# Spreading the field copies, moving the DNN product into the next body, turning rows ahead of the keys

**Profile.** How to read it: one execution, slowest core, us unless ns; L and a number is a source line. 1 busy time by engine, 2 the same in 40 slices (tenths; PEclk the granted TensorE clock), 3 DMA queues, 4 the chain that set the end, 5 groups by cost and what they waited for, 6 DMA issues and landing times.

```text
span 1256.9 us, 62260 instructions
## 1 busy us (share of the span) xinstructions
PE 1179.4 (94%) x26847; PEld 1063.1 (85%) x26847; DVE 894.5 (71%) x1629; ACT 890.6 (71%) x1459; POOL 396.6 (32%) x424
## 2 busy tenths in 40 slices
PE   3689999999999999999999999999999999999986
PEld 2588888888888888888888888888888888888974
DVE  2357777777777777777777777777777777777863
ACT  2467777777777777777777777777777777777753
POOL 4623323322332332333243233323323323332000
PEclk9799999999999999999999999999999999999997
DMA  2211211211121121122112112111211211221110
GB/s 65 58 43 53 60 43 49 56 46 50 50 54 42 50 56 44 51 54 52 44 50 56 41 51 56 50 47 50 54 42 50 58 44 49 54 50 46 25 28 10
DMA packets 42685, 60.64 MB, mean 48 GB/s; under 512 B 18432, under 2 KB 20120, under 8 KB 42652
## 3 DMA queue, kind: packets, MB, share of 16 engines
q1 hardware_dynamic: 30364, 34.96, 11.3%
q0 software_dynamic: 12288, 25.19, 7.5%
HBM read 26.53 MB, written 0.01 MB: 21 GB/s over the span
## 4 chain that ended last, share of the span: by engine, by line
PE 80%; DVE 7%; ACT 6%; issue 4%; DMA 1%; SPq 0%; POOL 0%; ACTq 0%; DVEq 0%; POOLq 0%
PE keys_ps L425 25%; PE values_ps L445 15%; PE scores_ps L381 15%; PE out_ps L367 8%; PE out_ps L360 6%; ACT keys L618 3%; PE out_ps L460 3%; PE values_ps L405 3%; DVE row_max L712 3%; DVE centred L717 3%; ACT values L594 2%; PE out_ps L399 2%; PE values_ps L417 2%; DMA blocks<-probsT 1%; SPq L291 0%
## 5 line engine op out<-in xcount | busy, mean ns | idle before, releaser
L322 POOL DMA_INDIRECT rows<-in_L_rec_emb_table_dram,ids_now x384 | 387.3, 1009 | 688.9 <-PE out_ps L460 589.2
L618 ACT COPY keys<-keys_ps 128x768 f32<-128x768 f32 x384 | 306.8, 799 | 146.2 <-PE keys_ps L425 137.7
L445 PE MATMUL values_ps<-wv_sb,input 128*128 128x128 f32 x2048 | 277.5, 279 | 18.5 <-ACT values L594 18.3
L445 PEld LDWEIGHTS values_ps<-wv_sb,input 128*128 128x128 f32 x2048 | 262.1, 192 | 37.4 <-ACT values L594 36.8
L712 DVE TENSOR_REDUCE row_max<-scores_ps 128x16 f32<-128x384 f32 x192 | 106.7, 556 | 206.7 <-PE scores_ps L381 206.7
L425 PE MATMUL keys_ps<-high,mT_high 128*128 128x384 f32 x768 | 235.5, 388 | 13.8 <-DVE low L742 13.8
L425 PE MATMUL keys_ps<-low,mT_high 128*128 128x384 f32 x768 | 198.1, 340 | 0.1
L425 PE MATMUL keys_ps<-high,mT_low 128*128 128x384 f32 x768 | 198.0, 339 | 0.0
L742 DVE TENSOR_TENSOR low<-input,high 128x768 fp32r<-128x768 f32 x192 | 178.5, 930 | 6.0 <-ACT high L585 6.0
L594 ACT COPY values<-values_ps 128x512 f32<-128x512 f32 x256 | 150.5, 588 | 44.9 <-PE values_ps L445 33.1
L630 ACT ACTIVATE probs<-centred 128x384 f32<-128x384 f32 x192 | 101.0, 526 | 106.4 <-DVE centred L717 102.4
(11 more groups left out here) (91 smaller groups left out, 1081.9 us busy)
## 6 DMA issues: line engine op xcount, KB each, us to landing
blocks<-probsT SPq DMA_DIRECT2D x512, 64.0 KB, 2.0
rows<-in_L_rec_emb_table_dram,ids_now POOLq DMA_INDIRECT x384, 2.5
w_sb<-in_L_rec_W_dram SPq DMA_DIRECT2D x1, 384.0 KB
x_int<-in_r_x_dram SPq DMA_DIRECT2D x1, 192.0 KB, 2.5
wq_sb<-in_L_rec_Wq_dram SPq DMA_DIRECT2D x1, 192.0 KB
wk_sb<-in_L_rec_Wk_dram SPq DMA_DIRECT2D x1, 192.0 KB
wv_sb<-in_L_rec_Wv_dram SPq DMA_DIRECT2D x1, 192.0 KB
cst<-consts_dram SPq DMA_DIRECT2D x1, 145.5 KB, 3.0
```

Of the source, the lines that this page charges most:

```text
L322: nc.gpsimd.indirect_dma_start(out=rows[:, s * GPS + k, :], out_offset=None, in_=emb_table, in_offset=bass.IndirectOffsetOnAxis(ap=ids_now ...
L445: last = nc.tensor.matmul(values_ps[:, (jt % TV) * E:(jt % TV + 1) * E], inputs[lay][:, p, jt * QB:(jt + 1) * QB, :].rearrange("p b f -> p ...
L618: nc.scalar.copy(keys[:, h, :, :].rearrange("p b f -> p (b f)").rearrange("p (c n) -> p c n", c=2), keys_ps[:, h, :, 0:HALF]).then_inc(key ...
```

**Old kernel.**

| what | value |
|---|---|
| median of 3 runs | 1257.03 us (1255.36 to 1261.22) |
| the profiled execution's own time | 1258.75 us |
| its span | 1256.9 us |
| PE (TensorE matmul) busy | 1179.4 us, 94% of the span |
| PEld (TensorE weight load) busy | 1063.1 us, 85% |
| DVE (VectorE) busy | 894.5 us, 71% |
| ACT (ScalarE) busy | 890.6 us, 71% |
| POOL (GpSimd) busy | 396.6 us, 32% |
| chain that ended last, by engine | PE 80%, DVE 7%, ACT 6%, issue 4%, DMA 1% |

**Reference program.**

```python
B, F, E, H, dh = 2048, 24, 128, 2, 64      # samples, fields, embedding, heads, head width
e = emb_table[x + OFFSETS]                  # 24 rows of 128 floats for each sample
att = e
for l in range(3):
    Q = (att @ Wq[l]).reshape(B, F, H, dh)
    K = (att @ Wk[l]).reshape(B, F, H, dh)
    V = (att @ Wv[l]).reshape(B, F, H, dh)
    scores = jnp.einsum('bfhd,bghd->bhfg', Q, K)
    probs = jax.nn.softmax(scores, axis=-1)
    att = jnp.einsum('bhfg,bghd->bfhd', probs, V).reshape(B, F, E) + att
att_out = att.reshape(B, F * E) @ final_w
h = jax.nn.relu(e.reshape(B, F * E) @ W1 + b1)
h = jax.nn.relu(h @ W2 + b2)
return jax.nn.sigmoid(att_out + jax.nn.sigmoid(h @ W3 + b3))
```

**Modification.** A pass's field copies (`copy_fields`, two sets) ran together in the step after their rows were turned. Now one runs at the end of step k % 3 = 1 and one at the end of step k % 3 = 2. The DNN product of a body moves from its step 5 to step 0 of the next body, between the residual and the mark products, which are now two functions. In last-layer steps the rows are turned ahead of the keys, and both heads' keys follow each other. ScalarE copies the first head's keys ahead of the exponentials where k % 3 = 1, copies the marks behind the exponentials, and copies the turned rows ahead of the keys. The number of filler instructions ahead of TensorE's program, which shifts where the code lies in memory, goes from 96 to 189.

```diff
@@ -59,7 +59,7 @@
 
 
     HALVES = (0,)
-    PAGE_FILL = 96
+    PAGE_FILL = 189
 
     x_rows = x.rearrange("b f -> (b f)").rearrange("(c n p) -> n c p", c=NG // P, p=P)
     w1_v = W1.rearrange("(f e) h -> e f h", f=F)
@@ -249,6 +249,10 @@
         def next_step(i, k):
             return (i, k + 1) if k + 1 < NP else (i + 1, 0)
 
+        def dnn_there(i):
+
+            return not isinstance(i, int) or 1 <= i <= NI
+
         def turns(i, k):
 
             return [] if k % L or isinstance(i, int) and i >= NI else [NSET // 2 * (k // L) + s for s in range(2)]
@@ -345,12 +349,11 @@
                 if earlier:
                     pe.wait_ge(att_done[at(earlier[1])[0]], count(*earlier))
 
-                if k % L == 1:
-                    i0, k0 = back(i, k + 2, 0)
-                    if turns(i0, k0):
-                        pe.wait_ge(e_copied, i0 * NSET + turns(i0, k0)[-1] + 1)
-                    if there(i0, k0):
-                        pe.wait_ge(marks_copied, count(i0, k0) * 2)
+                i0, k0 = back(i, k + (2 if k % L == 1 else 1), 0)
+                if turns(i0, k0):
+                    pe.wait_ge(e_copied, i0 * NSET + turns(i0, k0)[-1] + 1)
+                if there(i0, k0):
+                    pe.wait_ge(marks_copied, count(i0, k0) * 2)
                 pe.sem_inc(out_free, 1)
                 for jt in range(JT):
                     if lay in HALVES:
@@ -384,13 +387,11 @@
                         inputs[lay][:, p, m, :], keys[:, :, m, :], start=True, stop=True)
                 last.then_inc(scores_done[lay], 1)
 
-            def mark_products(i, k):
+            def residual_products(i, k):
 
                 lay, p = at(k)
                 i1, k1 = back(i - 1, k + 1, 0)
                 pe.wait_ge(att_done[LASTL - 1], count(i1, k1))
-                earlier = full_before(i, k)
-                pe.wait_ge(values_copied[at(earlier[1])[0]], count(*earlier) * 2)
                 done = full_before(*back(i, k, 2))
                 pe.wait_ge(att_done[at(done[1])[0]], count(*done))
                 by_quad = inputs[lay][:, p, :, 0:F].rearrange("p (j q) f -> p q j f", q=QB)
@@ -400,6 +401,16 @@
                             residual_ps[q * Q:(q + 1) * Q, c, :], mark_w[:, H, :],
                             by_quad[:, q, c * (JT // 2):(c + 1) * (JT // 2), :], start=True, stop=True)
                 last.then_inc(marks_done, 1)
+
+            def mark_products(i, k):
+
+                lay, p = at(k)
+                if k == 0 and dnn_there(i):
+                    pe.wait_ge(dnn_copied, i)
+                else:
+                    earlier = full_before(i, k)
+                    pe.wait_ge(values_copied[at(earlier[1])[0]], count(*earlier) * 2)
+                by_quad = inputs[lay][:, p, :, 0:F].rearrange("p (j q) f -> p q j f", q=QB)
                 for h in range(H):
                     for q in range(QB):
                         last = nc.tensor.matmul(
@@ -408,8 +419,9 @@
                 last.then_inc(marks_done, 1)
 
             def dnn_product(i):
-                pe.wait_ge(fields_done, i * NSET + NSET)
-                earlier = full_before(i, NP - 1)
+
+                pe.wait_ge(fields_done, i * NSET)
+                earlier = full_before(i, 0)
                 pe.wait_ge(values_copied[at(earlier[1])[0]], count(*earlier) * 2)
                 for m in range(FM):
                     for q in range(QB):
@@ -431,13 +443,11 @@
                 lay, p = at(k)
                 if part:
                     pe.wait_ge(values_copied[lay], count(i, k) * 2 - 1)
-                elif k == NP - 1:
-                    pe.wait_ge(dnn_copied, i + 1)
-                elif k % L == 1:
-                    i0, k0 = back(i, k, 1)
-                    if there(i0, k0):
-                        pe.wait_ge(marks_copied, count(i0, k0) * 2)
+                elif k % L == 1 and there(*back(i, k, 1)):
+                    pe.wait_ge(marks_copied, count(*back(i, k, 1)) * 2)
                 else:
+                    if k == 1 and dnn_there(i):
+                        pe.wait_ge(dnn_copied, i)
                     earlier = full_before(i, k)
                     if earlier:
                         pe.wait_ge(values_copied[at(earlier[1])[0]], count(*earlier) * 2)
@@ -470,17 +480,18 @@
                 if there(i1, k1):
                     scores(i1, k1)
                 if lay == LASTL and there(i, k):
+                    residual_products(i, k)
+                if k == 0 and dnn_there(i):
+                    dnn_product(i)
+                if lay == LASTL and there(i, k):
                     mark_products(i, k)
-                if k == NP - 1 and there(i, k):
-                    dnn_product(i)
+                if turns(i, k):
+                    turn_rows(i, k)
                 if k % L == 2 and there(i3, k3):
                     out_product(i3, k3)
                 if there(i, k):
                     pe.wait_ge(low_done[lay], count(i, k))
                     keys_product(i, k, 0)
-                if turns(i, k):
-                    turn_rows(i, k)
-                if there(i, k):
                     if lay != LASTL:
                         values_product(i, k, 0)
                     keys_product(i, k, 1)
@@ -629,13 +640,15 @@
                         act.wait_ge(probs_turned[at(k2)[0]], count(i2, k2))
                 nc.scalar.activation(probs[:, k % 2, 0:G, 0:F], centred[:], ACT.Exp).then_inc(exp_done[lay], 1)
 
-            def copy_marks(i, k):
+            def copy_residual(i, k):
                 i3, k3 = back(i, k, L)
                 act.wait_ge(marks_done, count(i, k) * 2 - 1)
                 if there(i3, k3):
                     act.wait_ge(marked_done, count(i3, k3))
                 nc.scalar.copy(marks[:, G:GM, :].rearrange("p (c j) f -> p c (j f)", c=2),
                                residual_ps).then_inc(marks_copied, 1)
+
+            def copy_marks(i, k):
                 act.wait_ge(marks_done, count(i, k) * 2)
                 nc.scalar.copy(marks[:, 0:G, :].rearrange("p g f -> p (g f)"), marks_ps).then_inc(marks_copied, 1)
 
@@ -648,24 +661,28 @@
                 if there(i2, k2):
                     high_part(i2, k2)
                 if lay == LASTL and there(i, k):
-                    copy_marks(i, k)
-                if k == NP - 1 and there(i, k):
-                    act.wait_ge(dnn_done, i + 1)
-                    nc.scalar.copy(h1_part[:, bass.ds(i * GS, GS)], dnn_ps).then_inc(dnn_copied, 1)
-                if turns(*back(i, k, 1)):
-                    i0, k0 = back(i, k, 1)
-                    for s in turns(i0, k0):
-                        copy_fields(i0, s)
+                    copy_residual(i, k)
+                if k == 0 and dnn_there(i):
+                    act.wait_ge(dnn_done, i)
+                    nc.scalar.copy(h1_part[:, bass.ds(i * GS - GS, GS)], dnn_ps).then_inc(dnn_copied, 1)
+
+                if k % L == 1 and there(i, k):
+                    copy_keys(i, k, 0)
                 if there(i1, k1):
                     exponentials(i1, k1)
-                if there(i, k):
-                    copy_keys(i, k, 0)
+                if lay == LASTL and there(i, k):
+                    copy_marks(i, k)
                 for n, s in enumerate(turns(i, k)):
                     copy_rows(i, s, n)
                 if there(i, k):
+                    if k % L != 1:
+                        copy_keys(i, k, 0)
                     if lay != LASTL:
                         copy_values(i, k, 0)
                     copy_keys(i, k, 1)
+
+                if k % L and turns(i, k - k % L):
+                    copy_fields(i, turns(i, k - k % L)[k % L - 1])
 
             for lay in range(L):
                 act.wait_ge(w_turned, lay + 1)
```

**Estimate beforehand.** TensorE, busy for 94% of the span, was taken to bound the kernel. The terms -29 - 16 + 22 + 12 = -11 us gave about 1246 us, with 1228 to 1263 us in 8 of 10 cases.

**Effect.** New time over old: 1.019, so slower.

The changed kernel takes 1280.99 us (median of 4 runs, 1280.57 to 1285.3) against 1257.85 us before; the ratio is 1.019, with a 95% interval of 1.0157 to 1.0223. The profiled spans are 1279.0 and 1256.9 us, so 22.1 us are to be found in the two traces.

What follows compares the result with a forecast made beforehand.

Steps and rivals of the forecast that it cites:

- the change adds and takes away no work: Whole kernel: no work added or taken away, so only holes closed and opened in TensorE's list count.
- The keys ahead of the exponentials: In 64 k % 3 = 1 steps, ScalarE copies the values 0.45 us earlier, so TensorE waits less: 29 us less.
- The rows turned first: At the end of last-layer steps, the out product's wait for row copies goes: 0.25 us in 64 steps, 16 us less.
- The field copies: At the end of k % 3 = 2, one delays the second values' copy in 64 last-layer steps: 22 us more.
- the strongest way to slower: Late ScalarE list in last-layer steps costs 0.8 us each: 51 us for 22, 1275 us; slower by over 0.5%: 0.24.
- The wait for the DNN's copy: At step 0 mark products wait for the DNN product's copy: 0.4 us in each of 31 bodies, 12 us more.

**Why the prediction was wrong.**

**What the outcome is made of.** I forecast 1246 us, 11 us faster; the kernel takes 1281 us, 23 us slower. The main cause is where one of the two field copies was put. At the end of the steps with k % 3 = 2 it stands ahead of the copy of the second values, for which TensorE waits next. With both field copies at the end of k % 3 = 1 instead, and TensorE's program untouched, the kernel took 1253.07 us, 27.9 us less than the changed kernel, and was faster than the kernel before (ratio 0.9941, 0.9927 to 0.9955). (It was timed on another occasion; compared by the ratios to the kernel before, it is 31 us less, and its body of the loop is 0.92 us shorter, 28.5 us over 31 bodies.) The second cause is 93 more filler instructions at the front of TensorE's program: its first transpose starts at 29.78 us for 15.57, and with 93 of the 189 moved into waits of the first bodies the kernel took 1269.01 us, 12.0 us less (15 by the ratios). Either cost put aside, the kernel comes down by more than half of what it lost. The two were not put aside together.

**The filler: the step that failed.** The diff raises the number of filler instructions ahead of TensorE's program from 96 to 189, and the prediction did not price this constant at all. I said that the change adds and takes away no work and summed the steps of the loop alone. Both numbers stood in what I had: the trace before has TensorE's first transpose at 15.60 us behind 96 fillers, with its inputs on the chip long before, and the diff adds 93. 15.6 x 93 / 96 = 15 us would have been a fair estimate; 14.2 us was measured. It alone turns the forecast of -11 us into +3.

The filler is the largest part of what the forecast missed, and not the whole. From -11 us to the +23 us of the traces' sum below it is 34 us: 14.2 for the filler, 9.3 for scores and out products where the change added two waits, 6 by which the gain of turning the rows first was put too high, 5.9 for the scores of steps 1 and 4, 3 for the DNN product with its wait (15 for 12), less 4.3 that the scores ahead of the residual products gave.

**Why the filler can't simply be dropped.** The changed kernel with the old 96 took 1533.15 us. Its instruction queue moved 279 packets for 28, 8.7 more in each looped body, and TensorE stood still up to 4.12 us at a time, with its clock granted at 0.50 right behind the standstill. The kernel before with 189 took 1362.6 us, with 145 packets for 27. So of the two numbers each goes with one order of the code, and the number belongs to the change. That the DNN product's move is what asks for the new number, because one product fewer stands unrolled ahead of the loop, was argued from the diff and not tried. The Trainium skill's page "Runtime: NRT & Kernel Launch", section "Instruction fetch mechanics", says that TensorE's instruction memory holds 128 KiB and is refilled in blocks of 16 KiB. The packets of 16.4 KB agree with the block; that a loop that touches one block too many is then fetched again is my reading, in line with the packet counts (in every body in one kernel, mostly in every second in the other), and the size of the memory itself is shown by no run here.

**The keys ahead of the exponentials: right.** I said that with the first head's keys copied ahead of the exponentials ScalarE would copy the first values 0.45 us earlier in each of 64 steps, and TensorE would wait that much less for them: 29 us. The group with that wait, the second keys, went from 1.63 and 1.66 us to 1.17: 0.95 us a body, 29 us over 31 bodies.

**The rows turned first: right in direction, too large.** I said that with the rows turned ahead of the keys the out product would no longer wait for their copies, 0.25 us in 64 steps, 16 us. With the out product behind them the keys and turned rows gave 0.33 us a body, 10 us. The row copies now end over a microsecond before the out product, and its loads still sit idle 0.25 us, for 0.33 before. So most of that idle time was not the wait for the rows; what it is, no run shows.

**The field copies: right in kind, too small.** I said that the field copy at the end of k % 3 = 2 would make the copy of the second values late, and TensorE with it, and priced this at 22 us. The residual groups alone grew by 0.70 us a body (22 us), but undoing the placement gave 27.9 us, because the mark products of step 3 (0.95 us for 0.85) and the scores of step 4 (0.99 us for 0.82) came back too. I had named a heavier case as the strongest way to slower, 51 us for this copy and 1275 us in all; the copy cost about 28 us, and the time ended beyond 1275 for other reasons.

**The wait for the DNN's copy: right.** I said that the mark products would wait for the copy of the DNN product out of the shared bank, 12 us in all, and TensorE's waits show 12.9 us, 31 times 0.4.

**The added waits: missed.** The change makes the out products of k % 3 = 2 wait for the rows' and the marks' copies, which are long done. I took a fulfilled wait for free. Scores and out product of these steps grew by 0.30 us a body (9.3 us), and in a kernel without the two waits 0.11 us came back in each step, which would be 6.8 us of it. That kernel's whole time can't show it, since its loop was fetched anew; its trace does.

**The sum again**, with the sizes measured: -29 (keys first) - 10 (rows first) + 22 (residual groups) + 0.49 x 31 = 15 (DNN product with its wait) + 9.3 (scores and out product) + 0.19 x 31 = 5.9 (scores of steps 1 and 4) - 4.3 (scores ahead of the residual products) + 14.2 (filler) = +23.1 us, beside 22.1 between the spans. What stays open is how the field copy at the end of k % 3 = 2 lengthens the scores of step 4, 0.17 us a body more than with both copies at the end of k % 3 = 1: the group took 0.83 to 1.14 us there, and 0.82 in every body without it, and no wait in the profile accounts for it.

**What to carry to other kernels.**

In a program that one engine's in-order list feeds, ask of every copy that is moved what stands right behind it and who waits for that: one copy of 0.9 us in each pass cost 28 us more at the end of one step than at the end of the step before. Price every line of a diff, the constants too; a filler at the front of the engine that all others wait for costs its issue time in full, 0.153 us each here, and in a place where that engine waits anyway it cost next to nothing (12 to 15 us came back, of 14.2). When an experiment changes the length of a looped program, look at the instruction queue's packets first; if they rise from 28 to 279, the time is no answer to the question asked, and an edit that leaves the bounding engine's code as it was is the better test.

**What the runs showed of the hardware.**

- Moving the loop's code by 93 instructions cost 88 us in the kernel before (1359.0 us of span, less the 14.2 us at the start and the 1256.9 before), with 118 more packets of instructions that fell into 13 of the 29 looped bodies, and 257 us the other way in the changed kernel, with 251 more packets, 8.7 in each body: 0.75 and 1.0 us for each packet of 16.4 KB. It shows as idle time "issue" ahead of and within a group of matmuls, up to 4.12 us at a time.
- Part of that cost is TensorE's clock: behind such a standstill the granted clock was 0.50 from 725 to 730 us, and TensorE's busy time over the kernel grew by 39 of the 88 us (1179.4 to 1218.7) and by 74 of the 257 us (1184.1 to 1258.2).
- Where the loop was not fetched anew, no packet of instructions moved between 200 and 1150 us.
- TensorE took 0.153 us for each instruction that only raises a semaphore.
- Two fulfilled waits ahead of a matmul cost 0.11 us together in a list in which the loads otherwise follow without a gap.
- The way from a TensorE product over a 0.21 us ScalarE copy back to TensorE held TensorE up 0.4 us, even with ScalarE idle.
